# Moving an exponential, a relu and expert products in the last steps of a fused attention and expert kernel

**Trace summary.** One profiled execution on the slowest core, in us unless ns is written; L12 is line 12 of the kernel. 1 busy time (PEld: TensorE's weight loads), 2 busy tenths in 40 slices (PEclk: granted clock), 3 DMA queues, 4 the chain that ended last, 5 costly groups with the idle time before them and its releaser, 6 DMA issues.

```text
span 367.6 us, 7268 instructions
## 1 busy us (share of the span) xinstructions
PE 333.4 (91%) x2372; PEld 257.2 (70%) x2388; DVE 203.5 (55%) x606; ACT 197.9 (54%) x697; POOL 116.6 (32%) x171
## 2 busy tenths in 40 slices
PE   6999999999999789798898999979998889989896
PEld 5457856567797667576676876658677677767786
DVE  1522243625244875849559487676755885653643
ACT  1221123254554626467497576884748587956241
POOL 2050200012112224445645546664235443320100
PEclk9899999999999999999999999998999999989989
DMA  4995560510015012213041130411302241000000
GB/s 130 314 335 163 176 179 1 153 57 0 2 17 213 0 28 80 56 49 69 17 110 28 44 70 21 110 27 44 66 0 70 42 92 32 1 16 0 18 0 16
DMA packets 47658, 26.12 MB, mean 71 GB/s; under 512 B 22789, under 2 KB 44165, under 8 KB 47493
## 3 DMA queue, kind: packets, MB, share of 16 engines
q1 hardware_dynamic: 47188, 25.58, 25.8%
q10 hardware_dynamic: 432, 0.08, 0.1%
HBM read 21.97 MB, written 3.67 MB: 70 GB/s over the span
## 4 chain that ended last, share of the span: by engine, by line
PE 66%; DVE 14%; ACT 10%; issue 7%; DMA 2%; SPq 0%; DVEq 0%; ACTq 0%
PE bank L720 7%; PE bank L585 7%; PE bank L489 6%; PE bank L569 6%; PE bank L507 6%; PE bank L597 5%; PE bank L738 5%; PE bank L621 5%; PE bank L519 4%; PE bank L493 4%; PE bank L572 3%; ACT prob L880 3%; DVE negmax L1075 3%; DVE k L1091 2%; PE bank L612 2%
## 5 line engine op out<-in xcount | busy, mean ns | idle before, releaser
L1075 DVE TENSOR_REDUCE negmax<-bank 128x4 f32<-128x512 f32 x64 | 44.1, 689 | 39.8 <-PE bank L585 24.2
L412 POOL TENSOR_TENSOR prob<-prob,rinv 128x512 f32<-128x512 f32 x32 | 33.3, 1042 | 93.3 <-DVE rinv L1081 93.2
L880 ACT ACTIVATE prob<-bank,negmax 128x128 f32<-128x128 f32 x128 | 45.0, 364 | 25.5 <-DVE negmax L1075 25.5
L889 ACT ACTIVATE probT<-bank 128x512 f32<-128x512 f32 x64 | 37.8, 594 | 4.4 <-PE bank L597 4.2
L585 PE MATMUL bank<-k,q 128*128 128x256 f32 x128 | 34.1, 388 | 2.9 <-ACT prob L880 2.8
L738 PE MATMUL bank<-hid_all,xTw 128*128 128x128 f32 x256 | 35.8, 285 | 0.4 <-ACT xTw L908 0.4
L908 ACT ACTIVATE xTw<-bank 128x512 f32<-128x512 f32 x32 | 18.9, 597 | 31.8 <-PE bank L720 27.7
L738 PEld LDWEIGHTS bank<-hid_all,xTw 128*128 128x128 f32 x256 | 32.5, 195 | 4.6 <-issue 3.5
L720 PE MATMUL bank<-sT,hid_all 128*128 128x256 f32 x128 | 34.8, 410 | 0.3 <-ACT xTw L908 0.3
L989 DVE TENSOR_SCALAR hid_all<-bank 128x512 f32<-128x512 f32 x20 | 13.7, 691 | 32.8 <-PE bank L489 18.7
L1154 DVE SCALAR_TENSOR_TENSOR sT<-bank,wtok,sT 128x128 f32<-128x128 f32 x64 | 19.4, 345 | 19.2 <-PE bank L738 19.2
(11 more groups left out here) (151 smaller groups left out, 665.1 us busy)
## 6 DMA issues: line engine op xcount, KB each, us to landing
ew<-in_L_cond_expert_wi SPq DMA_DIRECT2D x8, 512.0 KB, 4.0
ew<-in_L_cond_expert_wo SPq DMA_DIRECT2D x8, 512.0 KB, 5.3
k_dram<-pieces SPq DMA_DIRECT2D x24, 96.0 KB, 1.7
ew<-q_dram SPq DMA_DIRECT2D x24, 96.0 KB
ew<-k_dram SPq DMA_DIRECT2D x24, 96.0 KB
hid_all<-in_L_ffn_w SPq DMA_DIRECT2D x1, 1024.0 KB, 4.9
sw<-in_L_cond_share_wi SPq DMA_DIRECT2D x3, 256.0 KB, 4.8
sw<-in_L_cond_share_wo SPq DMA_DIRECT2D x3, 256.0 KB, 5.7
```

The source lines that it names most:

```text
L412: g.tensor_tensor(part, part, rinv[t][b % 2][:, heads].unsqueeze(2).broadcast_to([P, HG, P]), ALU.mult).then_inc(norm_done[t], 1)
L880: last = a_(prob[t][b % 2][:, head, :], shown, ACT.Exp, bias=negmax[t][b % 2][:, head:head + 1], accum_out=rowsum[t][b % 2][:, head:head + 1])
L889: a_(probT[t][m % 2][:, :, :], b_probT[t][:, :], ACT.Copy).then_inc(pT_done[t], 1)
L1075: v.tensor_reduce(negmax[t][b % 2][:, g * HG:(g + 1) * HG], shown[:, :].rearrange("p (h k) -> p h k", h=HG), AX.X, ALU.max, negate=True).t ...
```

**Old kernel.**

- time, median of 3 runs: 368.93 us (365.77 to 368.98)
- profiled execution: 369.58 us, span 367.6 us
- TensorE matmul busy: 333.4 us (91%)
- ScalarE busy: 197.9 us (54%)
- VectorE busy: 203.5 us (55%)
- GpSimd busy: 116.6 us (32%)
- mean granted TensorE clock: 0.981 of full speed

**Reference program.**

```python
x = x + attn(cond(x, itok_B_0_2))                # first attention, heads of 64
u = cond2(x, itok_B_0_8)                         # adapter: relu(x W1 + b1) W2 + b2 + x, normed
y = u + attention(layernorm(u, ln1_w))           # second attention, then the product with c_proj ("cp")
probs = softmax(layernorm(y, ln2_w) @ router_w)  # the router; top 2 of 8 experts
h = gelu(einsum('nc,ecf->enf', z, w1e))          # z = layernorm(y, ln2_w)
y_all = einsum('enf,efc->nec', h, w2e)
out = x + y + sum of the two chosen y_all, weighted by probs
```

**Change tried.** On ScalarE the router's exponential moves from the start of steps 8, 10 and 12 to behind the first copies of transposed probabilities, and in every step with an adapter the adapter's relu moves ahead of the second attention's exponentials of g = 0. A new place "w" is added between the y transpose and the output product of the first attention; expert units 3, 7, 15 and 20 go there, units 4 to 6 stand one head group later, and units 21 to 23 stand later, so that no unit is left at place "b" of step 12, ahead of the last product with c_proj (`output2`).

```diff
-        units_at = {(B, 1): (0,), (B, 2): (1,), (B, 3): (2,), (B, "a"): (3,),
-                    (B + 1, 0): (4,), (B + 1, 1): (5,), (B + 1, 2): (6,), (B + 1, 3): (7,),
+        units_at = {(B, 1): (0,), (B, 2): (1,), (B, 3): (2,), (B, "w"): (3,),
+                    (B + 1, 1): (4,), (B + 1, 2): (5,), (B + 1, 3): (6,), (B + 1, "w"): (7,),
                     (B + 2, 0): (8,), (B + 2, 1): (9,), (B + 2, 2): (10,), (B + 2, 3): (11,),
-                    (B + 3, 0): (12,), (B + 3, 1): (13,), (B + 3, 2): (14,), (B + 3, 3): (15,),
+                    (B + 3, 0): (12,), (B + 3, 1): (13,), (B + 3, 2): (14,), (B + 3, "w"): (15,),
                     (B + 4, 0): (16,), (B + 4, 1): (17,), (B + 4, 2): (18,), (B + 4, 3): (19,),
-                    (B + 4, "a"): (20,), (B + 4, "b"): (21,), (B + 4, "d"): (22,), (B + 5, 0): (23,)}
+                    (B + 4, "w"): (20,), (B + 4, "d"): (21,), (B + 5, 0): (22,), (B + 5, 1): (23,)}
@@ TensorE, end of a step
                 if a is not None:
                     y_transpose(a)
+                moe(step, "w")
                 if c1 is not None:
                     output1(c1)
                 moe(step, "a")
@@ ScalarE
-                if step in weights_at:
-                    router_exp(weights_at[step])
                 for g in range(NG):
                     if c1 is not None:
                         evac_probs(0, c1, g)
...
                     if c2 is not None:
                         evac_probs(1, c2, g)
...
-                    if n2 is not None:
-                        exponentials(1, n2, g)
                     if a is not None and g == 0:
                         act.wait_ge(f1_mm, 5 * a + 2)
                         a_(hA[:, :], b_adapt[0:A, 128:256], ACT.Relu, bias=ab1[a % 2][:, :]).then_inc(hA_done, 1)
+                    if g == 0 and step in weights_at:
+                        router_exp(weights_at[step])
+                    if n2 is not None:
+                        exponentials(1, n2, g)
@@ VectorE, end of a step
                     v.tensor_tensor(x2[:, c1, :], b_out1[:, 0:D], xbo[:, c1, :], ALU.add).then_inc(x2_done, 1)
+                moe_adds(step, "w")
                 moe_adds(step, "a")
```

**Effect.** The edit saved 0.75% of the run time.

| | before | after |
|---|---|---|
| time, median | 367.31 us (364.18 to 369.3) | 364.36 us (363.03 to 366.48) |
| ratio, 95% interval | | 0.9925 [0.9901, 0.9948] |
| profiled execution | 369.58 us, span 367.6 us | 364.36 us, span 362.3 us |
| granted clock of the profiled execution | 0.981 | 1.000 |
| mean granted clock over the executions | 0.987 | 0.998 |

The time before is the median over more executions than were known ahead of the prediction; its mean clock is that of the 35 executions beside the first experiments. The ratio is 2.75 us of 367.31 us: faster, by less than 1%.

What follows compares the result with a forecast made beforehand. In the drain, the last 115 us, TensorE runs in order and nearly full, so only its short waits on ScalarE and VectorE copies can be won: 1.8 + 0.5 + 0.4 + 0.8 = 3.5 us, giving 365.4 us, between 361.8 and 368.3.

Steps and rivals of the forecast that it cites:

- Copies ahead of the router's exponential: Starts of steps 8, 10 and 12: transposes stop waiting for copies behind the table load; 0.7, 0.6 and 0.5 us, 1.8 us.
- Expert product ahead of the output product in step 8: Step 8: an expert product of 0.9 us fills the wait of about 0.7 us for the values' evacuation; 0.5 us.
- Units at steps 9 and 11: Steps 9 and 11: moved expert units fill waits that ScalarE's last exponentials set anyway; 0 us.
- Relu ahead of the exponentials: Adapter's relu: its one wait of 1.0 us goes, but VectorE still waits for the exponentials' sums; 0.4 us.
- The cp product sooner: End chain, last cp product to z transpose: one expert unit less ahead gives 0.8 us, less VectorE adds between.
- The way to the slower side: Steps 8 and 10: late table load and router weights hold VectorE's row maxima, ScalarE limits; about 371 us; slower: 0.07.

Runs made afterwards that it cites:

- the first experiments: First of them: the kernel before, run once more unchanged; 367.55 us, ratio 1.0022 [0.9993, 1.0051]. The 35 executions of the same kernel ran beside it.

**Why the prediction was right in time and wrong in its sum.**

The forecast was 365.4 us, between 361.8 and 368.3 us, from 368.93 us, as a sum of four gains in the order of the work: 3.5 us. Measured were 364.36 us against 367.31 us, ratio 0.9925 [0.9901, 0.9948], which is 2.75 us. The main cause of that is one that the forecast did not have: TensorE's granted clock. Over the executions it averaged 0.987 before and 0.998 after. The order of the work is worth about 0.8 us, read from stretches with no fall of the clock in them, and about 2 of the 2.75 us are left for the clock. The unchanged kernel shows the same: its one execution at a clock of 1.000 took 363.76 us, and those at 0.986 took 367.17 to 369.23 us. Products that nobody reads, put into waits of the kernel before, raised its clock to 0.994 and made it faster (ratio 0.9968 [0.9944, 0.9992]). And with units 3, 4 to 7 and 15 (the early ones of the moved expert products) back in their old places, the rest of the change had a mean clock of 0.992 and took 0.9915 of the time before; when such products filled the same waits, it had 0.999 and took 0.9885. The expert products that now stand in waits keep the clock up in the same way, with work that had to be done anyway.

Point by point:

- **Copies ahead of the router's exponential, 1.8 us forecast, about 0.7 us measured.** The wait of 0.71 us at step 8 was rightly seen. Of the 2.7 us that the sum started from, 0.43 us lies in step 11, which has no router exponential. With ScalarE's order alone changed, step 8 became 0.36 us and step 12 0.34 us shorter (0.7 and 0.5 us forecast). Step 10 gave nothing: from its predecessor's z transpose (the normed y, for the router) to its own it took 16.63 us before and 16.69 us after. Its end hangs on ScalarE's last copy of probabilities, which stands behind the exponentials; it began 13.81 us after the first of these z transposes before and 14.15 us after, although the first copy came sooner. The mis-sized term took TensorE's wait for the gain, where the engine waited for was itself the limit.
- **Expert product ahead of the output product in step 8, 0.5 us forecast, 0.66 us measured.** Step 8 took 22.88 us before, 22.52 us with ScalarE's order alone and 21.86 us with everything.
- **Units at steps 9 and 11, forecast 0.** By order step 9 lost 0.5 us (from its adapter transpose to its z transpose 13.54 us before and 14.05 us after), since unit 7 now stands between the y and the z transpose and delays the latter (13.41 us with units 3, 4 to 7 and 15 back in their old places), and step 11 stayed at 14.42 us. Read by the order alone the forecast was near; but these units keep TensorE at work where it waited. ScalarE's new order with the early units alone took 363.60 us at a mean clock of 0.996, and with the late units alone 365.23 us at 0.992. How much of the whole gain is theirs is not settled: the intervals of the two ratios, 0.9877 [0.9853, 0.9901] and 0.9915 [0.9888, 0.9941], overlap.
- **Relu ahead of the exponentials, 0.4 us forecast, 0.14 us measured.** With ScalarE's order alone changed, step 9 went from 13.54 to 13.40 us. The wait of 1.0 us for the relu is gone, but the table load now comes after the relu, so the exponentials begin later, and with the whole change TensorE waits 0.92 us for the next copy instead. Moving the units without the relu gave a wait of 1.89 us and no gain at all (ratio 1.0013 [0.9983, 1.0043]): the two parts of the change need one another.
- **The cp product sooner, 0.8 us forecast, 0 measured.** This step failed outright. The product needs the copy of the z transpose from the same bank, and on VectorE that copy stands behind the add of unit 20. With the other unit gone from ahead of it TensorE waited 0.88 us for the copy, and from z transpose to z transpose the end took 4.68 us with and without the change. With these late units put back, and all else changed, the kernel took 363.60 us: they are not needed for the gain.
- **The way to the slower side** was that the late table load would make ScalarE the limit. Something like it came in step 10, where the last copy on ScalarE came no sooner and nothing was won, but the kernel as a whole did not get slower.

The time came out near the forecast by luck, because two errors met: the gains by order were 0.8 us instead of 3.5 us, and the clock, which the sum put at nothing, gave about 2 us. Of the three outcomes the forecast gave "faster by over 1%" 0.49 and "within 1%", which came, 0.44.

What stays open: the split of 0.8 and 2 us rests on undisturbed stretches of single traces and has an uncertainty of some tenths. The start of the kernel, which the change does not touch, also differs between executions: its first 16 expert matmuls took 8.83 us in the trace before and 8.38 and 7.18 us in two traces after. How often each start occurs in the executions without a trace is not known, so its share in the 2 us is open. Why a given wait is followed by a fall in one execution and not in another was not tried.

**What to carry to other kernels.**

Look at the granted clock of several executions before summing waits, and check that two traces agree in the stretches ahead of the change before subtracting one from the other. Where TensorE waits often, each wait may cost twice, once as idle time and once as matmuls at half clock behind it. Work that has to be done anyway is best put into such waits even where the chain through them is set by another engine and nothing is won by order. And before counting on a product that is issued sooner, follow all that it waits for, a copy on another engine out of the same bank too, and what stands ahead of that copy.

**What the runs showed of the hardware.**

- TensorE's clock fell to half behind short waits. Ahead of the fall at step 11 of the kernel before, the longest wait was 1.00 us and the next 0.38 us; then the granted clock was 0.51 of full speed (1.2 of 2.4 GHz). The same wait in another execution was not followed by a fall. The Trainium skill, "TensorE: Matmul & The Clock Gate", section "A second HAM failure mode: psum-queue depth-cycling", tells of a kernel whose short idling between groups of matmuls was frequent enough to make the clock swing; this case's traces agree, with 0.51 and 0.53 behind such stretches and 1.00 behind the same stretches when they were filled.
- A fall costs what follows it: 1.47 us for an output product of 16 matmuls (3.49 us against 2.02 us), and about 1.6 us for a whole step with one (19.27 against 17.66 us in step 12, 25.55 against 23.97 us for step 7), but little where TensorE would have waited anyway: at the end, 3.16 us of matmuls at the lower clock replaced 1.97 us of matmuls and 1.1 us of waiting for gelus.
- The recorded clock does not show every slow stretch: the first 16 expert matmuls took 8.38 us in one execution of the changed kernel and 7.18 us in another, both at a recorded clock of 1.00 from 8 to 12 us. The cause was not looked for.
- The table load on ScalarE took 1.28 us wherever the exponentials followed a gelu. Changing its place did not remove it: both traces have 14 loads.
